# Unused products at the start and the place of the first local block's sums in a one-core decoder

### What does this kernel compute?

```python
def _L0_attn_ref(input_feature, Wq, bq, Wk, bk, Wv, bv, Wfb, bfb, Wo, bo, g1, b1, g2, b2):
    x = layer_norm(input_feature, g1, b1)
    q = x @ Wq + bq
    k = x @ Wk + bk
    v = x @ Wv + bv
    out_f = local_attn(windows(q, False), windows(k, False), windows(v, False))[:, :, 1, :]
    out_r = local_attn(windows(q, True), windows(k, True), windows(v, True))[:, :, 1, :]
    out = jnp.concatenate([out_f, out_r], axis=2) @ Wfb + bfb
    out = layer_norm(out + x, g2, b2)
    return jax.nn.gelu(out @ Wo + bo, approximate=False)
...
x = x + _L0_attn_ref(_layernorm(x, axis=-1), ...)
x = x + _L0_xattn_ref(ctx_1024, _layernorm(x, axis=-1), ...)
```

### What does the change do?

The first run of unused products has 32 in place of 48, and the later one of `WARM // 8` keeps its six. The sums of the first local block are issued ahead of the second block's scores, and the unused products before and after them, five and nine, are gone. The eighth piece of the projections, (2, 1), uses bank 7 in place of bank 6. ScalarE repeats the first block's inverse and biases the first residual earlier, and rounds the first lot of the context after that. VectorE does the first block's inverse, adding up and division ahead of the third block's products.

```diff
-        WARM = 48
+        WARM = 32
...
-        PIECE_BANK = (3, 4, 5, 6, 7, 6, 7, 6, 7)
+        PIECE_BANK = (3, 4, 5, 6, 7, 6, 7, 7, 7)
...
             opening_turn(pe, 0)
             project(pe, 0)
             project(pe, 1)
-            keep_clock(pe, 0, WARM // 8)
+            keep_clock(pe, 0, 6)
             opening_turn(pe, 1)
             local_scores(pe, 0)
             for n in range(2, 7):
                 project(pe, n)
+            local_sums(pe, 0)
             local_scores(pe, 1)
             project(pe, 7)
-            keep_clock(pe, 0, 5)
-            local_sums(pe, 0)
-            keep_clock(pe, 0, 9)
             local_spread(pe, 0)
             project(pe, 8)
             join(pe, 0)
...
             local_exp(act, 0)
             keep_piece(act, 5)
             keep_piece(act, 6)
+            local_repeat(act, 0)
             keep_piece(act, 7)
+            bias_residual(act, 0)
             round_lots(act, range(0, 1))
-            local_repeat(act, 0)
-            bias_residual(act, 0)
             keep_piece(act, 8)
...
             local_products(dve, 1)
-            local_products(dve, 2)
             local_invert(dve, 0)
             local_add_up(dve, 0)
             local_divide(dve, 0)
+            local_products(dve, 2)
             local_shift(dve, 1)
```

### What did one profiled run look like?

The page is one execution under the profiler, slowest core; times in us unless marked ns, Lnnn a source line. Parts: engine busy times, 40 slices in busy tenths (PEclk is TensorE's granted clock), DMA queues, the critical chain, the costliest instruction groups (busy, mean ns, idle before and its releaser), DMA issues. The chain is left out here.

```text
span 665.9 us, 14897 instructions
## 1 busy us (share of the span) xinstructions
PE 623.1 (94%) x5771; PEld 468.7 (70%) x5771; DVE 557.0 (84%) x1166; ACT 459.2 (69%) x774; POOL 311.6 (47%) x414
## 2 busy tenths in 40 slices
PE   8998799999998898899999998999999889999993
PEld 6777689999988864233333367799989788677773
DVE  4878799999998758998887458999999993888887
ACT  2675788887877465456667757787878897866661
POOL 1576348575566750222210238297988876010001
PEclk9999999999999999999999999999999999999997
DMA  8200000000008001000000021211010000000001
GB/s 261 93 1 1 2 1 1 2 1 2 1 2 253 2 12 46 9 1 1 1 1 1 1 64 33 64 33 33 1 34 2 1 1 2 1 2 1 2 1 32
DMA packets 11101, 16.84 MB, mean 25 GB/s; under 512 B 1548, under 2 KB 8856, under 8 KB 10776
## 3 DMA queue, kind: packets, MB, share of 16 engines
q1 hardware_dynamic: 10888, 15.89, 8.0%
q10 hardware_dynamic: 144, 0.01, 0.0%
HBM read 10.13 MB, written 0.52 MB: 16 GB/s over the span
## 5 line engine op out<-in xcount | busy, mean ns | idle before, releaser
L1013 ACT ACTIVATE BIG<-BIG,PBIAS 128x512 f32<-128x512 f32 x208 | 143.6, 710 | 39.8 <-DVE BIG L1098 39.4
L1058 DVE TENSOR_TENSOR RM<-PS,RM 128x512 f32<-128x512 f32 x192 | 128.0, 676 | 19.9 <-ACT BIG L1033 16.5
L1033 ACT ACTIVATE BIG<-PS 128x512 f32<-128x512 f32 x208 | 119.8, 580 | 27.9 <-PE PS L948 23.9
L1098 DVE TENSOR_TENSOR BIG<-BIG,PS 128x512 f32<-128x512 f32 x200 | 131.7, 677 | 0.7 <-PE PS L994 0.7
L924 POOL TENSOR_TENSOR BIG<-BIG 128x512 f16<-128x512 f32 x96 | 111.7, 1165 | 11.0 <-ACT BIG L1018 4.0
L946 PE MATMUL PS<-QH,CT 128*128 128x256 f16 (+1 forms) x408 | 111.2, 273 | 3.7 <-DVE RM L1055 2.2
L976 PE MATMUL PS<-VN,BIG 128*128 128x129 f32 x832 | 111.7, 277 | 0.0
L948 PE MATMUL PS<-QH,CT 128*128 128x256 f16 (+1 forms) x408 | 111.2, 273 | 0.0
L947 PE MATMUL PS<-QL,CT 128*128 128x256 f16 (+1 forms) x408 | 111.2, 272 | 0.0
L1719 ACT ACTIVATE BIG<-PS 128x1024 f32<-128x1024 f32 (+3 forms) x96 | 73.7, 811 | 45.4 <-PE PS L1659 45.2
L976 PEld LDWEIGHTS PS<-VN,BIG 128*128 128x128 f32 x832 | 101.0, 191 | 0.9
(11 more groups left out here) (384 smaller groups left out, 1266.4 us busy)
## 6 DMA issues: line engine op xcount, KB each, us to landing
BIG<-BIG SPq DMA_DIRECT2D x2, 2048.0 KB, 8.6
VN<-in_ctx SPq DMA_DIRECT2D x1, 1664.0 KB
VN<-in_ctx SPq DMA_DIRECT2D x1, 1536.0 KB, 10.4
BIG<-in_L_ffn_W SPq DMA_DIRECT2D x6, 256.0 KB, 3.3
XN<-in_L_ffn_W SPq DMA_DIRECT2D x6, 256.0 KB, 2.9
BIG<-BIG SPq DMA_DIRECT2D x32, 32.0 KB, 1.8
XT<-in_L_ffn_W SPq DMA_DIRECT2D x4, 256.0 KB, 3.5
SQUARES<-in_squares SPq DMA_DIRECT2D x1, 960.0 KB, 6.5
```

What stands on the lines that cost most here:

```text
L1013: act.activation(slot(b), slot(b), ACT.Exp, bias=PBIAS[0:rows_of(chunk(b)[1]), :]).then_inc(s_pr, 1)
L1033: act.activation(slot(b), score_bank(b), ACT.Copy).then_inc(s_scc, 1)
L1058: dve.tensor_tensor(r, score_bank(b), r, ALU.max).then_inc(s_ring, 1)
L1098: dve.tensor_tensor(s2, s2, m.unsqueeze(1).broadcast_to([P, 2, QW]), ALU.subtract).then_inc(s_sub, 1)
```

### How long did it take before?

| | |
|---|---|
| time, median of 3 runs | 667.93 us (667.92 to 668.09) |
| the profiled execution: its time, its span | 667.91 us, 665.9 us |
| mean granted TensorE clock | 0.995 |
| TensorE products busy | 623.1 us, 94% of the span |
| VectorE busy | 557.0 us, 84% |
| ScalarE busy | 459.2 us, 69% |
| GpSimd busy | 311.6 us, 47% |

### Did it help?

The kernel now needs 0.58% more time.

The change made the kernel slower: 671.8 us (median of 20 runs, 667.87 to 675.1) against 667.92 us (20 runs, 666.96 to 668.68). The ratio is 1.0058, with a 95% interval of 1.0045 to 1.0071. The spread of one kernel's runs grew from 1.7 us to 7.2 us, and the mean granted clock of a run, 0.995 in the profile before, lies between 0.982 and 0.993 here. The five runs at 0.992 or 0.993 took 667.87 to 668.62 us, and the nine at 0.982 to 0.985 took 672.46 to 675.1 us. A kernel whose time moves with its clock from run to run has to be read by its clock first.

A forecast was written before the change was run, and what follows sets the result against it. TensorE, busy 94% of the span, sets the end, behind a head that runs as one dependent chain, mostly through VectorE. 667.93 - 1.5 = 666.4, with a little from the reordering 666.3 us; range 665.3 to 667.5.

The forecast's parts named there:

- the first local products start 1.5 us sooner: In the head, TensorE's first local products could start at about 11.45 instead of 12.96, 1.5 us gained.
- 16 of them cost about 0.11 us each, 1.7 us: At the kernel's start, the 16 unused products removed from the first run of 48 take about 0.11 us each, 1.7 us.
- the first division ends near 23.2 us: In the head, the first block's division on VectorE should end near 23.2 instead of 26.4, about 3 us sooner.
- the reordering is worth between nothing and 0.4 us: In the head, first block's sums ahead of second block's scores: one wait swapped for another, gain between nothing and 0.4 us.
- both prices, 1.35 and 2.69 us: The third block's products on VectorE, before the second block's reduction: 1.35 us undisturbed, 2.69 us beside GpSimd.
- nothing else moves the time: Behind the reordering the order is as before; first score product 1.4 to 1.7 us sooner, nothing later depending on fixed time.
- the strongest way to the other side: TensorE idles over 1 us in the head, loses its faster rate, the 1.5 us are eaten: about 669.0 us; slower 0.12.
- what the head saves moves all behind it forward: From the head to the kernel's end, everything behind the head comes sooner by the same amount that the head saves.

### Why was the prediction wrong?

The change made the kernel slower, 671.8 us against 667.92 us, because it opened two waits on TensorE in the head (0.93 us ahead of the first block's sums, 2.31 us ahead of the second's), behind which the granted clock fell to half, for some ten microseconds (32 to 42 us) in the profiled execution. The number that shows it: with both waits filled by 28 unused products, and nothing else changed, the time went back to 668.6 us, against 668.06 us for the kernel before in the same session (ratio 1.0004, 0.9995 to 1.0013), and the spread from 7.2 us to 1.4 us.

Point by point:

- That the first local products start 1.5 us sooner, since 16 unused products less bring the first half's chain forward and the second half's normalisation does not move: right for the two profiled executions (11.34 for 12.96, 1.6 us), but with luck. The unused products go slowly at first and faster later, and the moment of the rise differs between executions. In an execution with 48 products and all the rest of the change it came 2.5 us sooner than in the profile before, the first run took 6.73 us instead of 8.03, and the local products stood at 11.66. Against such an execution 32 products gain 0.3 us at most (11.34 to 11.51 in the six profiles with 32). How often the kernel before has one is open.
- That 16 of them cost about 0.11 us each, 1.7 us: right. Two executions whose rate rose at about the same time took 6.73 us for 48 and 5.04 us for 32, 1.69 us apart. The profiles before and after the change differ by 2.73 us (8.03 to 5.30), because the rate rose at about 7.0 us in the one and 5.0 us in the other. Of that, 1.82 us reached the bias pass behind the turning of the first half: TensorE waited 0.34 us for VectorE's normalised tiles, and the four transposes took 1.01 us in place of 0.60.
- That the first division ends near 23.2 us: nearly right, it ended at 23.64 (26.40 before).
- That the reordering is worth between nothing and 0.4 us: wrong. The third block's products ran beside GpSimd again and took 2.29 us, so the second block's reduction gained 0.55 us and not 1.3 to 1.6. By itself the order cost 1.0 us even at the full clock: from the first local products to the attention's first score product it took 32.39 us with both waits filled, and 31.35 us with the 32 products alone (31.36 us before the change). The prediction had seen both prices, 1.35 and 2.69 us, and summed with the low one.
- That nothing else moves the time, and that TensorE keeps its faster rate: this is the step that failed. The loss of that rate behind idle time ahead of the second block's sums was named as the strongest way to the other side, with 669.0 us for it and 0.12 for slower in all. The profile before showed 0.15 us of idle time there, so the wait was new, and 14 unused products stood around the first block's sums, which the change takes out. The price was too small as well: from 32 to 42 us TensorE's products took nearly twice as long (18 of them 3.52 us for 1.91), and VectorE waited 3.64 us for one of them. The net loss in the head was 4.3 us in the profiled execution.
- That what the head saves moves all behind it forward: not always. With 32 products in place of 48 and no reordering, the first score product came 1.49 us sooner and the second chunk's scores ended 0.02 us later than before, since the clock fell at a wait of 2.23 us between the two, at the start of the second chunk of queries (0.50 over 82 to 84 us). The median was 667.77 us against 668.26 us, ratio 0.9996 (0.9986 to 1.0007), so even without the reordering the 1.5 us did not arrive. That the kernel before can start sooner than in its profile, as said above, is a second possible reason; no run sets the two apart.

The two waits were told apart by filling them. With the long one filled alone the time was 670.4 us, and in the profile the clock fell behind the short one; with the short one filled alone it was 671.9 us, and the clock fell behind the long one. The long one comes from VectorE's order: with the short wait filled and the third block's products put back ahead of the first inverse, the wait was gone and the time 665.22 us, 0.35% faster than before the change (ratio 0.9965, 0.9952 to 0.9978). There the attention's first score product came 2.65 us sooner than before the change, and it took 30.26 us from the first local products, 1.09 us less than with the 32 products alone. So the rest of the reordering (the first block's sums first on TensorE, ScalarE's new order, the other bank, six unused products fewer; not taken apart) is worth about 1.1 us, and one moved line on VectorE and the two waits without unused products in them turned it into a loss.

The Trainium skill, "TensorE: Matmul & The Clock Gate", Part 1, "What's actually happening", says that the gate knows only two states, half and full, and that the moment at which it judges is not tied to the program, so that one kernel's runs differ. The windows that lie within one state show 0.50 or 1.00, and the changed kernel's 20 runs spread over 7.2 us: the traces agree. That the moment of judging makes the spread is the page's account; no run here sets it apart from others.

Left open: why a wait brings a fall at one time and not at another. Its length alone does not tell. The wait of 2.3 to 2.65 us brought one in all three profiles that have it, the one of 0.93 us ahead of the first block's sums in two of three (not in the changed kernel's own), and a wait of 0.93 us at about 10 us, ahead of the first projections, in none of eight. The wait at the second chunk's start, 2.2 us in all eight profiles, came with a fall in five (the changed kernel, 48 products with the rest of the change, 32 products alone, the long wait filled, both filled) and with none in three (before, the short wait filled, the products put back). It was not filled in any run. How often the kernel before pays for it can't be told from one profile.

### What carries over to other kernels?

When a change moves or removes work on an engine that keeps its clock by being busy, list the idle stretches that it opens on that engine, not only the chain that it shortens. One of 0.93 us was enough here in some executions, and the fall can come two to three microseconds later, where nothing was changed. Unused products are part of the schedule: where an order changes, they have to move with the new waits. And put movable work of one engine into a wait that this engine already has, not behind the wait: the same three products on VectorE cost nothing at 18.49 us, inside a wait for TensorE's first sums, and cost 2.3 us of the chain at 23.55 us, behind it.

### What did the runs show of the hardware?

A wait of TensorE of 0.93 us was followed by a clock at half about 2 us later (with the long wait filled it ended at 18.23, and the window of 20 to 24 us shows 0.57), in some executions only. Behind the wait of 2.31 us, which ended at 29.38, the fall came at about 32 us; with 48 products at the start and the rest of the change, it began inside the wait of 2.65 us, at about 31.5 us for an end at 32.32. There the half rate lasted to past 48 us, with TensorE busy for 97% of 32 to 48 us (15.50 of 16 us). At half clock the products take nearly twice as long, 18 of them 3.52 us for 1.91, and a group of eight transposes 1.06 us for 0.61.

At the start of the kernel the unused products speed up too, from 4 or 5 to 7 or 8 in a window of half a microsecond, at about 4.5 us in two executions and 7.0 us in another, while the profile's granted clock reads 1.00 in every window from the start. There the rate of the products tells what the clock's column does not.

Three products of 128x342 elements on VectorE took 1.35 us alone, 2.29 us with GpSimd's subtraction beside them for 1.6 us, 2.68 us with GpSimd's own products beside them, and 3.21 us, in one profile, with the subtraction beside them for 2.5 us. The Trainium skill, "GPSIMD Engine Reference", section "Specifications", states that the two engines share their interface to the local memory, with contention where a VectorE instruction has two inputs there. These have two, and the four durations agree with it.
